# Ordering a graph's edges by source with a compare-and-exchange network instead of a counting sort and a scatter

### Which function is being tuned?

```python
def _L1_gnn_ref(x, edge_index, W1, W2):            # two of these aggregations, self-loops appended
    ...
    h = x @ W;  norm = dinv[src] * dinv[dst];  msgs = h[src] * norm[:, None]
    return jax.ops.segment_sum(msgs, dst, num_segments=n)

# x: (50000, 256) f32; src: 50000 random nodes; dst: 50000 nodes, already in order
x = _layernorm(x + _L0_gnn_ref(...))   # gin: segment_sum(x[dst], src), then two products
x = _layernorm(x + _L1_gnn_ref(...))   # gcn: two aggregations of rows of src, by dst
x = _layernorm(x + _L2_gnn_ref(...))   # hops: twice segment_sum(edge_weight * x[dst], src), product
x = _layernorm(x + _L3_gnn_ref(...))   # gat: attention over x[src], x[dst] of each edge
```

### Which lines change?

The edges by source are ordered by a bitonic network on VectorE, in a block with 128 partitions of W = 512. Source and destination are packed into one 32-bit word of float type, and the words are compared as they are. `units` yields 166 units: 133 exchanges at a distance, 14 turns (transposes), 3 exchanges between partitions (`partner`) and 16 negations. The ordered words go to DRAM in one transfer and come back in the layout of T columns. The counting of edges by source is done with two step functions for each tile, both on ScalarE, and a matmul: 22 of the 49 groups beside the network, the other 27 in `gin_e`, where `ends` then makes the table `end` at group 27. The weights are ordered by a second pass of the same network that carries them along; its units are spread over the groups of `gcn1_e` and `gcn2_e` on VectorE, whose loop over groups is written out there. `histogram` and the source's `place` and `sorted_tables` are gone.

```diff
--- before.py
+++ after.py
...
+W = 512
+MIDDLE = 25088
+TOP = 3.3e38
...
+class Network:
+    UNITS = 166
...
+    def exchange(self, e, d):
+        def halves(m):
+            v = m[:, :].rearrange("p (b two d) -> p b two d", two=2, d=d)
+            return v[:, :, 0, :], v[:, :, 1, :]
+        (a, b), (low, high) = halves(self.now()), halves(self.key[1 - self.at])
+        if self.along is None:
+            self.then(e, e.tensor_tensor(out=low, in0=a, in1=b, op=ALU.min),
+                      e.tensor_tensor(out=high, in0=a, in1=b, op=ALU.max))
+        else:
+            mine, other = halves(self.now_along())
+            greater = self.greater[:, 0:W // 2].rearrange("p (b d) -> p b d", d=d)
+            kept = self.kept[:, :].rearrange("p (b d) -> p b d", d=d)
+            self.then(e, e.tensor_tensor(out=greater, in0=a, in1=b, op=ALU.is_gt),
+                      e.tensor_copy(kept, mine),
+                      e.tensor_tensor(out=low, in0=a, in1=b, op=ALU.min),
+                      e.tensor_tensor(out=high, in0=a, in1=b, op=ALU.max))
+            self.then(e, e.copy_predicated(mine, greater, other))
+            self.then(e, e.copy_predicated(other, greater, kept))
+        self.at = 1 - self.at
+    def partner(self, e, q):
+        c = self.c
+        sign = c.sign[:, q:q + 1]
+        step = 1 << q
+        self.then(e, e.tensor_scalar(self.now()[:, :], self.now()[:, :], sign, None, ALU.mult))
+        mine, theirs = self.now(), self.key[1 - self.at]
+        def swapped(to, of):
+            return [e.tensor_copy(to[p:p + step, :], of[p ^ step:(p ^ step) + step, :]) for p in range(0, P, step)]
+        self.then(e, *swapped(theirs, mine))
+        if self.along is not None:
+            carried, carried_theirs = self.now_along(), self.along[1 - self.along_at]
+            self.then(e, *swapped(carried_theirs, carried))
+            self.then(e, e.scalar_tensor_tensor(out=self.greater[:, :], in0=theirs[:, :], scalar=-1.0, in1=mine[:, :],
+                                                op0=ALU.mult, op1=ALU.is_lt))
+            self.then(e, e.copy_predicated(carried[:, :], self.greater[:, :], carried_theirs[:, :]))
+        self.then(e, e.scalar_tensor_tensor(out=theirs[:, :], in0=theirs[:, :], scalar=-1.0, in1=mine[:, :],
+                                            op0=ALU.mult, op1=ALU.min))
+        self.at = 1 - self.at
+        self.then(e, e.tensor_scalar(self.now()[:, :], self.now()[:, :], sign, None, ALU.mult))
+    def turn(self, e):
+        self.then(e, e.transpose(self.key[1 - self.at][:, :], self.now()[:, :]))
+        self.at = 1 - self.at
+        if self.along is not None:
+            self.then(e, e.transpose(self.along[1 - self.along_at][:, :], self.now_along()[:, :]))
+            self.along_at = 1 - self.along_at
+    def units(self, e):
+        sign = self.c.sign
+        self.then(e, self.negate(e, self.now()[:, :].rearrange("p (b two d) -> p b two d", two=2, d=2)[:, :, 1, :]))
+        yield
+        for k in range(1, 10):
+            for j in reversed(range(k)):
+                self.exchange(e, 1 << j)
+                yield
+            x = self.now()
+            if k < 8:
+                self.then(e, self.negate(e, x[:, :].rearrange("p (b d) -> p b d", d=4 << k)[:, :, 1 << k:3 << k]))
+            elif k == 8:
+                self.then(e, self.negate(e, x[:, 0:W // 2], sign[:, 0:1]), self.negate(e, x[:, W // 2:W], sign[:, 7:8]))
+            else:
+                self.then(e, self.negate(e, x[:, :], sign[:, 8:9]))
+            yield
+        for k in range(10, 17):
+            for q in reversed(range(5, max(5, k - 9))):
+                self.partner(e, q)
+                yield
+            self.turn(e)
+            yield
+            for q in reversed(range(min(5, k - 9))):
+                self.exchange(e, 1 << q)
+                yield
+            self.turn(e)
+            yield
+            for j in reversed(range(9)):
+                self.exchange(e, 1 << j)
+                yield
+            if k < 16:
+                self.then(e, self.negate(e, self.now()[:, :], sign[:, k - 1:k] if k < 15 else sign[:, 6:7]))
+                yield
...
+class WeightSort:
+    AFTER = (2, 6)
...
+    def step(self, e, g, t):
+        if t not in self.AFTER or (t == self.AFTER[1] and g % 4 == 0) or not self.left:
+            return
+        if self.unit is None:
+            self.unit = self.units(e)
+        self.left = next(self.unit, "over") != "over"
+    def store(self, e):
+        assert not self.left
+        s = self.c.s
+        e.wait_ge(self.in_order, 1)
+        e.dma_start(self.moved[0:s.NP].rearrange("(p f) -> p f", f=W), self.edges["weight"][0:s.NP // W, :]
+                    ).then_inc(self.stored, 16)
+        e.wait_ge(self.stored, 16)
...
+class SourceSort:
...
+    def step_group(self, e, g, b):
+        if not first(g):
+            e.wait_ge(self.stepped, (g - R + 1) * G)
+        e.activation(self.near[b][:, 0, :], cols(self.not_hi, g), ACT.Copy)
+        e.activation(self.near[b][:, 1, :], cols(self.not_lo, g), ACT.Copy).then_inc(self.copied, 1)
+        e.wait_ge(self.copied, g + 1)
+    def step_tile(self, e, g, b, t):
+        if later(g):
+            e.wait_ge(self.counted, g * G + (t + 1 - G))
+        e.activation(self.step_hi[t][:, :], self.c.iota_free[:, 0:P], ACT.Sign, bias=self.near[b][:, 0, t:t + 1])
+        e.activation(self.step_lo[t][:, :], self.c.iota_free[:, :], ACT.Sign, bias=self.near[b][:, 1, t:t + 1]
+                     ).then_inc(self.stepped, 1)
+    def count_tile(self, e, g, t, stop=False):
+        e.wait_ge(self.stepped, g * G + (t + 1))
+        e.matmul(self.hist_ps[:, 0:self.s.T], self.step_hi[t][:, :], self.step_lo[t][:, :],
+                 start=(first(g) and g == 0 and t == 0), stop=stop, skip_group_check=True).then_inc(self.counted, 1)
...
+                    words(e, then, edges["key"], key_f, edges["other"][:, 0:T], tmp, word, T)
+                    for _ in network.units(e):
+                        pass
+                    assert network.at == 0
+                    e.sem_inc(in_order, 1)
...
+                @block.sync
+                def _(e):
+                    rows = s.NP // W
+                    e.wait_ge(in_order, 1)
+                    e.dma_start(self.sorted_dram[0:s.NP].rearrange("(p f) -> p f", f=W), word[0:rows, :]).then_inc(stored, 16)
+                    e.wait_ge(stored, 16)
+                    e.dma_start(ordered[:, :], self.sorted_dram[0:s.NP].rearrange("(p t) -> p t", t=T)).then_inc(loaded, 16)
+                @block.tensor
+                def _(e):
+                    for g in range(self.part):
+                        for t in range(G):
+                            self.count_tile(e, g, t)
+                    e.wait_ge(keys, 1)
+                    e.transpose(row_ps[:, 0:P], first_key[:, 0:1].broadcast_to([P, P]), c.ident[:, :]).then_inc(row, 1)
+                @block.scalar
+                def _(e):
+                    e.wait_ge(self.split, 1)
+                    for g in range(self.part):
+                        self.step_group(e, g, g % R)
+                        for t in range(G):
+                            self.step_tile(e, g, g % R, t)
...
-    def histogram(self):
...
@@ edge_phase, block.vector @@
-                def body(g, b):
+                def body(g, b, counting=False):
                     copy_ahead(s, g, b, copies)
+                    if counts and isinstance(g, int) and g == s.full:
+                        counts.ends(e, prepare[4])
...
-                run_groups(e, s, body)
+                        if sorter:
+                            sorter.step(e, g, t)
+                if sorter:
+                    for g in range(NG):
+                        body(g, g % R)
+                else:
+                    run_groups(e, s, body, 1 if counts else 0)
                 e.wait_ge(carried, 1)
                 e.tensor_copy(fixed[:, :], carry_ps[:, 0:D]).then_inc(fix_sum, 1)
@@ edge_phase, block.scalar @@
-                def body(g, b):
+                def body(g, b, counting=False):
+                    if counting:
+                        counts.step_group(e, g + counts.part, (b + counts.part) % R)
                     for t in range(G):
+                        if counting:
+                            counts.step_tile(e, g + counts.part, (b + counts.part) % R, t)
...
@@ gnn_stack @@
-        constants(nc, c, runs, tables)
-        with ExitStack() as held:
-            sort = EdgeSort(nc, c, "src", by_src, sorted_src, held)
-            sort.split(a["src"], a["dst"], a["edge_weight"], edge_src, edge_dst)
-            sort.histogram()
-            sort.place()
-        sorted_tables(nc, c, "src", sorted_src, by_src)
-        with ExitStack() as held:
-            sort = EdgeSort(nc, c, "dst", by_dst, sorted_dst, held)
-            with ExitStack() as prep:
-                edge_phase(nc, c, "gin_e", a["x"], by_src, runs, beside=sort,
```

(162 more changed lines are left out.)

132 lines of the change are left out of this document (116 added, 16 removed).

### Where does the old version spend its time?

One profiled execution on the slowest core, in us unless ns is written; L12 is line 12 of the kernel. 1 busy time (PEld: TensorE's weight loads), 2 busy tenths in 40 slices (PEclk: granted clock), 3 DMA queues, 4 the chain that ended last, 5 costly groups with the idle time before them and its releaser, 6 DMA issues. The chain is left out here.

```text
span 6520.7 us, 108210 instructions
## 1 busy us (share of the span) xinstructions
PE 4213.1 (65%) x19701; PEld 3004.1 (46%) x19701; DVE 4261.2 (65%) x14223; ACT 3627.1 (56%) x9625; POOL 4526.4 (69%) x4722
## 2 busy tenths in 40 slices
PE   8888434499800078830038887998998987666665
PEld 2444200277700056620025556776776776444443
DVE  8888777689844422334458886665666775777776
ACT  8877233266623345533348886565665665555555
POOL 0776777577577777767776665776776776777775
PEclk9999655699955599965569999999999998888887
DMA  0000466699866699966678887888998998455544
GB/s 5 3 4 3 152 206 207 187 292 297 275 201 210 211 270 293 292 211 209 212 243 305 309 311 261 317 319 294 320 317 265 314 315 263 143 161 159 156 156 138
DMA packets 400098, 1435.61 MB, mean 220 GB/s; under 512 B 112686, under 2 KB 169180, under 8 KB 293640
## 3 DMA queue, kind: packets, MB, share of 16 engines
q1 hardware_dynamic: 185912, 936.43, 39.4%
q0 software_dynamic: 213968, 497.09, 28.8%
HBM read 883.37 MB, written 570.66 MB: 223 GB/s over the span
## 5 line engine op out<-in xcount | busy, mean ns | idle before, releaser
L149 POOL DMA_INDIRECT gcn_e_rows<-z,gcn_e_index x784 | 740.7, 945 | 304.8 <-issue 226.5
L1010 PE MATMUL hop_e_out_ps<-w_hop,hop_e_hT 128*128 128x260 f32 x3136 | 830.6, 388 | 0.0
L1295 PE MATMUL gcn_n_out_ps<-w_gcn,gcn_n_hT 128*128 128x256 f32 x3136 | 812.6, 382 | 0.0
L824 DVE SCALAR_TENSOR_TENSOR gcn_e_run_ps<-gcn_e_run_ps,gcn_e_flag,gcn_e_rows 128x256 f32<-128x256 f32 x784 | 386.4, 493 | 576.1 <-DMA gcn_e_rows<-z,gcn_e_index 546.7
L841 ACT ACTIVATE gcn_e_run<-gcn_e_run_ps 128x256 f32<-128x256 f32 x784 | 300.2, 383 | 701.6 <-DVE gcn_e_run_ps L824 655.1
L893 PE MATMUL gcn_e_carry<-gcn_e_run,dst_fix 128*128 128x256 f32 x4 | 2.4, 715 | 1009.6 <-ACT gcn_e_run L841 1009.6
L666 POOL DMA_INDIRECT sorted_src<-src_rec_now,src_pos_now x392 | 376.2, 960 | 309.8 <-DVE src_pos_now L533 194.6
L1010 PEld LDWEIGHTS hop_e_out_ps<-w_hop,hop_e_hT 128*128 128x128 f32 x3136 | 537.3, 191 | 65.7 <-ACT hop_e_hT L1042 10.1
L1295 PEld LDWEIGHTS gcn_n_out_ps<-w_gcn,gcn_n_hT 128*128 128x128 f32 x3136 | 538.8, 192 | 41.1
L1745 PE MATMUL gat_out_ps<-w_gat,gat_hT 128*128 128x260 f32 x1568 | 529.9, 472 | 0.2
L149 POOL DMA_INDIRECT gcn_n_A<-runs,gcn_n_index x424 | 410.7, 969 | 152.8 <-issue 118.6
(11 more groups left out here) (346 smaller groups left out, 12928.8 us busy)
## 6 DMA issues: line engine op xcount, KB each, us to landing
gcn_n_X<-z SPq DMA_DIRECT2D x98, 1024.0 KB
runs<-gcn_e_run SPq DMA_DIRECT2D x96, 1024.0 KB
x<-gcn_n_O SPq DMA_DIRECT2D x49, 1040.0 KB
hop<-hop_e_made SPq DMA_DIRECT2D x49, 1040.0 KB
hop_e_first_made<-hop SPq DMA_DIRECT2D x49, 1040.0 KB
hops<-hop_e_made SPq DMA_DIRECT2D x49, 1040.0 KB
hop_n_X<-x SPq DMA_DIRECT2D x49, 1040.0 KB
z<-gin_n_O SPq DMA_DIRECT2D x49, 1024.0 KB
```

The source lines that it names most:

```text
L149: return e.indirect_dma_start(out=out, out_offset=None, in_=table, in_offset=bass.IndirectOffsetOnAxis(ap=index, axis=0))
L824: e.scalar_tensor_tensor(out=out, in0=before, scalar=flag[b][:, t:t + 1], in1=rows[b][:, t, :], op0=ALU.mult, op1=ALU.add).then_inc(summed, 1)
L1010: last = e.matmul(out_ps[o][:, 0:WIDE], hT[t % RINGS][:, k, :], weight[:, k, :], start=(k == 0), stop=(k == KC - 1))
L1295: last = e.matmul(dst, hT[o][:, k, :], weight[:, k, :], start=(k == 0 and bias is None), stop=(k == KC - 1))
```

### What were the times without the change?

| | before |
|---|---|
| device time, median of 3 | 6533.02 us (6530.88 to 6538.38) |
| the profiled execution's own time | 6522.42 us |
| its span in the trace | 6520.7 us |
| busy over the span: PE, DVE | 4213.1 us (65%), 4261.2 us (65%) |
| busy over the span: ACT, POOL | 3627.1 us (56%), 4526.4 us (69%) |
| mean granted TensorE clock | 0.829 |
| bytes moved by DMA | 1435.61 MB |

### What happened to the run time?

The edit saved 6.6% of the run time.

| | before | after |
|---|---|---|
| device time, median of 4 | 6531.95 us (6530.05 to 6538.38) | 6098.05 us (6092.52 to 6110.93) |
| profiled execution, span | 6520.7 us | 6096.0 us |
| busy: DVE, POOL | 65%, 69% | 68%, 68% |
| mean granted TensorE clock | 0.829 | 0.820 |

The ratio is 0.9337, 95% interval 0.9321 to 0.9353: faster by 434 us.

The account below looks back on a forecast made before the run. The ordering by source was taken to lie whole on the path, and the longer of two chains to end its replacement: 6533 - 480 + 15 + 20 = 6088 us, 8 times in 10 between 6050 and 6150.

Parts of the forecast that it names:

- The direction and its reason: Ahead of gin_e's first gather: the ordering by source, 702 us, lies whole on the path; chance of faster 0.97.
- the start of gin_e: gin_e's first gather should start at about 220 us instead of 702, about 480 us less.
- two smaller costs: Given back: 15 us in gin_e for ScalarE's counting steps, 20 us in gcn1_e and gcn2_e together for the weight units.
- The new block: Sorting block ahead of gin_e: the longer of two chains sets its end, first gather at about 220 us.
- Three terms: Sorting block: some 30 us of constants and loads, ScalarE's steps 1.0 us a tile, 176 us for 22 groups.
- Which chain ends the block: Sorting block: ScalarE's steps, 176 us, against VectorE's exchanges 120, other work about 40 and DRAM round trip 6.
- VectorE's own chain: Sorting block: 133 exchanges of 0.9 us, 120 us; turns, partners, negations, packing, tables about 40; DRAM round trip 6.
- The weight pass: In gcn1_e and gcn2_e: 166 units, about 400 us of VectorE, fit beside the gathers; 20 us allowed for both.
- The rival: In gcn1_e and gcn2_e: a weight unit costs 8 us, stages grow some 730 us, about 6800 us; slower 0.02.

### Why was the prediction right, and where it was wrong?

The forecast was 6088 us with a range of 6050 to 6150; the kernel took 6098.05 us. The direction and its reason hold. But that the total came so close is luck: the start of gin_e came 59 us earlier than forecast, two smaller costs were put some 14 us too high, and a loss of 92 us in a stage that the diff doesn't touch was not foreseen.

**The main cause: the placing and its scatter are gone.** In the old kernel the placing of the edges by source, whose 392 scatter DMAs GpSimd issued one each 1.26 us while VectorE, TensorE and ScalarE worked out their positions, ran before the first gather of gin_e with no other stage beside it. The old kernel with the placing alone left out took 5949.33 us against 6492.43 on the same chip, and its first gather came at 160.5 us instead of 701.7. The network's first gather came at 162.8 us: the network and the new way of counting cost what the old counting did, and the placing's 540 us are the gain. Of these, GpSimd waited 39.4 us for VectorE, mostly soon after two idle times of VectorE itself that came at each of the 10 turns of the placing's loop and that nothing in the profile ended (26.4 and 13.3 us in all); they look like those of gcn2_n below, but no run shows their cause.

**The new block was priced too high.** The prediction put the first gather at 220 us, a saving of 480 us; it came at 162.8, a saving of 539. Three terms were mis-sized. The constants and loads ahead of the first step were put at 30 us and took 10.7. A tile's two steps on ScalarE were taken as the sum of two durations with the copies, 1.0 us, 176 us for 176 tiles; the steps ran from 10.7 to 159.5 us, 149 us, because a pair starts 0.81 us after the last although its durations add up to 1.0. The two terms add up to 206 us, and the 14 us from there to 220 had no term; from the last step to the first gather it was 3.3 us. The Trainium skill (Perfetto Trace Analysis, "Summary: the profiler window per engine type") says that for VectorE and ScalarE the recorded window runs until the write is acknowledged; the trace agrees as far as it shows it, as the next instruction's record starts 0.1 us before the last one's ends.

**Which chain ends the block was right.** It was forecast that ScalarE's steps would be the longer one. With the steps made narrow in 21 of 22 groups the first gather moved from 162.8 to 156.0 us, and with every exchange of the network done twice to 261.8. The two chains end within 7 us of each other. VectorE's own chain, put at about 196 us with the loads, lets gin_e start at 156.0 where the steps don't hold it up; its exchange was put at 0.9 us and takes 0.80.

**gin_e: wrong in kind, and a small term.** The counting steps of 27 groups in gin_e were expected to make ScalarE the slowest engine there, at 1.4 us for each tile, and to cost 15 us. The stage took 544.3 us against 541.0, and it took 540.2 to 546.9 us in other runs with the same code. The pair of steps repeats each 0.81 us; with ScalarE's other 0.38 us for a tile that is an estimated 1.19 us, less than the 1.26 us between two gathers. The gathers kept their pace: 227 in 290 us, in the middle of the counting as at the same place before the change. So ScalarE did not lead, and there was nothing to hide.

**The weight pass: right in size, for another reason.** It was forecast to fit beside the gathers of gcn1_e and gcn2_e and to cost 20 us, as VectorE would have little room. Without the pass the kernel took 5956.35 us, with it and with no stalls in gcn2_n 5976.27: 19.9 us. But VectorE was 71% busy in gcn1_e, not 80%, and still waited 114 us there for gathered rows. What grew are the gathers' own times on GpSimd: 784 of them were busy for 762.6 us with the pass and 741.5 without it. Why they take longer beside the pass is open. The forecast also took 1.29 us between two gathers from a stretch that reaches past the stage's last gather, at 2280.9 us; before the change they came each 1.25 us. Little hangs on that: it gave the stage 505 us, and the stage took 503.1.

**The term that was missing: gcn2_n, +92 us.** The sum took every stage that the diff doesn't edit at its old time. gcn2_n, the node stage ahead of the hops, went from 637.9 to 730.3 us. Once in each turn of its loop over four groups, a loop of 279 VectorE instructions, VectorE stood still 2.7 us ahead of the loop's first operation and 5.0 us ahead of its second, with nothing to wait for (77 us in all), and the queue that brings instructions moved 55 packets in the stage instead of 6. TensorE waited too, its granted clock in the stage fell from full speed to 0.92 on average, and its products took 17 us more. The change makes VectorE's program longer ahead of the loop, and so moves the loop. The changed kernel with 32 idle memsets ahead of it took 5976.27 us and gcn2_n 637.4 us, with 5 packets and the clock at full speed; with 256 memsets, on the same chip, it took 6070.40 us, 730.2 us and 55 packets. Three more kernels had no stalls either, 636.7 to 638.6 us; by their place in a period of 256 instructions their loops lay 32, 42 and, without the weight pass, 145 instructions from the bad one. So the loss comes from where the loop lies, not from the weight pass. The Trainium skill (Runtime: NRT & Kernel Launch, "Instruction fetch mechanics") states that an engine's instruction memory is refilled in blocks of 256 instructions, two of which are held for most engines, and that a taken branch out of them waits for a load. By that rule a loop of 279 instructions can lie in two blocks or touch three, and the measurements agree: a shift by 256 changes nothing, a shift by 32 ends the stalls. (The runs alone would also fit blocks of 64 or 128.) A wait at the head and another one operation later are what a block boundary close behind the head would give; that boundary is inferred from the two waits, not read.

**The rival** was that one unit of the weight pass takes 8 us, so that gcn1_e and gcn2_e grow by 730 us. The two, with gcn1_n between them, grew by 17 us; a predicated copy, the part that was feared, took 0.53 us.

### What carries over to other kernels?

A stage of hundreds of small indirect DMAs that has the core to itself can be worth replacing by a fixed network of VectorE operations: here 316 of them, with 878 more for the weights beside later gathers, took the place of 392 scatters and of the work for their positions. Price both sides by the distance from start to start, not by durations. After any change of code length, compare stages that were not edited: a stall with no releaser once for each turn of a loop, together with more packets on the instruction queue, points at the loop's place in the program, and some idle instructions ahead of it test that in one run. Here that is worth another 1.6% of the changed kernel (ratio 0.9206 instead of 0.9352 on one chip).

### What did the runs show of the hardware that was not expected?

- A VectorE loop of 279 instructions ran without a gap at one position and lost 7.7 us of VectorE's time at each of 10 turns at another, 92 us for its stage, together with a lower granted clock of TensorE (0.92 instead of 1.00); 32 small instructions ahead of it end the stalls, and 256 do not.
- Records of consecutive instructions on one engine overlap: a pair of ScalarE operations of 0.39 and 0.61 us repeats every 0.81 us, and a minimum and a maximum of 256 columns, 0.425 and 0.419 us by their records, cost 0.80 us when issued once more.
- GpSimd took 967 ns instead of 945 on average to issue a gather while VectorE ran the weight pass beside it, and 946 again with the pass left out.
- The kernel before took 6492.43 us on one chip and 6537.43 (one run) on another, 0.7% apart, so totals are compared only on one chip, and stages by their own lengths.
